# Operand addresses of TensorE, the gate weights' transposes, and the last expert's token numbers

**Trace summary.** How to read it: one execution, slowest core, us unless ns; L and a number is a source line. 1 busy time by engine, 2 the same in 40 slices (tenths; PEclk the granted TensorE clock), 3 DMA queues, 4 the chain that set the end, 5 groups by cost and what they waited for, 6 DMA issues and landing times.

```text
span 1022.5 us, 14581 instructions
## 1 busy us (share of the span) xinstructions
PE 1009.2 (99%) x4716; PEld 838.0 (82%) x4716; DVE 696.6 (68%) x961; ACT 608.0 (59%) x1084; POOL 497.5 (49%) x422
## 2 busy tenths in 40 slices
PE   8999999999999999999999999999999999999997
PEld 7788888888888888888888888788888888888885
DVE  4786577678576678575668576876667776666773
ACT  3336464356453355454345456488888788888774
POOL 0073356465366364365374578624445434445434
PEclk9999999999999999999999999999999999999999
DMA  7640011412251302252311144699999999999983
GB/s 213 230 94 1 22 62 52 144 35 76 67 186 63 144 28 66 73 186 73 124 42 52 62 138 151 221 274 266 247 262 258 271 262 273 256 256 274 256 231 42
DMA packets 181785, 154.12 MB, mean 151 GB/s; under 512 B 94936, under 2 KB 145624, under 8 KB 180456
## 3 DMA queue, kind: packets, MB, share of 16 engines
q1 hardware_dynamic: 171336, 126.19, 42.4%
q0 software_dynamic: 10400, 27.31, 10.3%
HBM read 112.27 MB, written 41.21 MB: 150 GB/s over the span
## 4 chain that ended last, share of the span: by engine, by line
PE 88%; DVE 1%; ACT 1%; issue 1%; POOL 0%; POOLq 0%; ACTq 0%; DVEq 0%
PE ps L1339 23%; PE ps L1341 23%; PE ps L1340 23%; PE ps L1555 11%; PE ps L1561 6%; PE ps L1383 1%; ACT wu_hi L557 0%; DVE xr_part L947 0%; POOL out L1309 0%; DVE pT_lo L761 0%; PE ps L1490 0%; ACT relu L714 0%; PE ps L1483 0%; POOLq L62 0%; DVE xr L959 0%
## 5 line engine op out<-in xcount | busy, mean ns | idle before, releaser
L1300 POOL TENSOR_TENSOR h_lo<-hsq,h_hi 128x512 fp32r<-128x512 f32 x64 | 83.2, 1299 | 189.9 <-ACT hsq L720 189.9
L1555 PE MATMUL ps<-xe,wu_hi 128*128 128x512 f32 x512 | 173.7, 397 | 0.3 <-DVE xe L1066 0.3
L761 DVE TENSOR_TENSOR wu_lo<-w_raw,wu_hi 128x1024 fp32r<-128x1024 f32 x128 | 152.4, 1221 | 13.1 <-ACT wu_hi L557 13.0
L599 ACT ACTIVATE ps<-prob_t 32x256 f32<-32x256 f32 x356 | 134.8, 379 | 22.3 <-DVE prob_t L998 18.0
L557 ACT ACTIVATE wu_hi<-w_raw 128x1024 fp32r<-128x1024 f32 x128 | 130.2, 1051 | 0.0
L1561 PE MATMUL ps<-xe,wu_lo 128*128 128x256 f32 x512 | 123.0, 281 | 0.0
L633 ACT ACTIVATE prob<-ps,neg_max 128x1024 f32<-128x1024 f32 x32 | 35.8, 1117 | 140.6 <-DVE neg_max L991 140.6
L1561 PEld LDWEIGHTS ps<-xe,wu_lo 128*128 128x128 f32 x512 | 96.8, 189 | 10.8
L1339 PE MATMUL ps<-xT_hi,z_hi 128*128 128x512 f32 x256 | 100.0, 391 | 0.1
L1339 PE MATMUL ps<-v_hi,pT_hi 128*128 128x512 f32 x256 | 100.1, 391 | 0.0
L1339 PE MATMUL ps<-wu_hi,h_hi 128*128 128x512 f32 x256 | 99.8, 390 | 0.1
(11 more groups left out here) (196 smaller groups left out, 2340.3 us busy)
## 6 DMA issues: line engine op xcount, KB each, us to landing
w_raw<-in_L_cond_w_key SPq DMA_DIRECT2D x64, 512.0 KB, 7.6
w_raw<-in_L_cond_w_value SPq DMA_DIRECT2D x64, 512.0 KB, 5.9
g_row<-gate_slots SPq DMA_DIRECT2D x16, 514.0 KB, 5.4
x<-in_x SPq DMA_DIRECT2D x4, 2048.0 KB, 9.5
out<-x SPq DMA_DIRECT2D x4, 2048.0 KB, 7.9
xrow<-xk_slots SPq DMA_DIRECT2D x64, 128.0 KB, 6.0
gate_rows<-xr SPq DMA_DIRECT2D x25, 256.0 KB, 2.0
xr<-gate_rows SPq DMA_DIRECT2D x100, 64.0 KB, 2.0
```

The lines of the kernel that those rows point to most:

```text
L599: op = nc.scalar.activation(out, in_, ACT.Copy)
L761: tt(out, in_, hi_part.bitcast(F32), ALU.subtract).then_inc(done, 1)
L1300: tt(h_lo[:, 2 * g:2 * g + 2, :].rearrange("p f n -> p (f n)"), hsq[:, g % 2, :], h_hi[:, 2 * g:2 * g + 2, :].rearrange("p f n -> p (f n)" ...
L1555: return nc.tensor.matmul(both, wu_hi[:, g, at:at + P], xe[:, c, :, :].rearrange("p k n -> p (k n)"), start=start, stop=stop)
```

**Timings so far.**

| | us |
|---|---|
| time, median of 3 runs | 1022.15 (1021.89 to 1022.51) |
| the profiled execution: its own time | 1024.24 |
| its span | 1022.5 |
| TensorE matmuls busy (4716 instructions) | 1009.2 |
| TensorE weight loads busy | 838.0 |
| VectorE busy | 696.6 |
| ScalarE busy | 608.0 |
| GpSimd busy | 497.5 |

**Task.**

```python
Q1 = X1e @ Wq1 + bq1;  K1 = X1e @ Wk1 + bk1        # X1e: cond, the same row for every token
Q2 = X2 @ Wq2 + bq2;   K2 = X2 @ Wk2 + bk2
V = concat(X1e, X2) @ Wv + bv
A = softmax(Q2 K2^T * s) - alpha * softmax(Q1 K1^T * s)
x = x + A @ V
...
xprev = concat(cond, x[:, :-1]);  dxprev = xprev - x
xk = x + dxprev * time_maa_k;     xr = x + dxprev * time_maa_r
e_idx = token_ids * 5099 % 16     # first 256 tokens of each expert are kept
h = square(relu(expert_in @ w_key));  y = (h @ w_value)[slot]
x = x + sigmoid(xr @ w_recept^T) * y
```

**Modification.** Three paddings move the tiles that follow them in SBUF. VectorE transposes the gate's matrix (loaded in blocks by four DMAs) in TensorE's place; in batch 0, for query tiles 1 to 6, ScalarE does 8 of the 16 block moves instead of 12 and VectorE's shifted rows come later. The last expert's token numbers are taken before the scatters of the expert ahead of it.

```diff
+        sb("to_sums", [P, 24], F32)                 # ahead of dx_lo / dx
...
+        sb("to_weights", [P, 24], F32)              # ahead of wrT_hi
...
-        sb("to_units", [P, 5 * DC * D - RAW * 2 * D - CT * GW], F32)
+        sb("to_units", [P, 5 * DC * D - RAW * 2 * D - CT * GW - 4], F32)   # ahead of wu_hi
...
+        def no_gate(b, i):
+            return b == 0 and 0 < i < J - 1
...
-            return 8 if i == 0 or ends(b, i) else ACT_MOVES
+            return 8 if i == 0 or ends(b, i) or no_gate(b, i) else ACT_MOVES
...
-            sp.dma_start(wr_raw[:], A["w_recept"].rearrange("(c p) d -> p c d", p=P)).then_inc(ld_wr, 16)
+            rows = A["w_recept"].rearrange("(s k) (a m) -> a k s m", k=32, a=4)
+            for a in range(4):
+                sp.dma_start(wr_raw[32 * a:32 * a + 32, :, :].rearrange("k c d -> k (c d)").rearrange(
+                    "k (s m) -> k s m", m=P), rows[a]).then_inc(ld_wr, 16)
...
+            def wr_transpose(g):                     # VectorE
+                if g == 0:
+                    dve.wait_ge(ld_wr, 64)
+                    dve.wait_ge(row_ok, 1)
+                elif g >= 2:
+                    dve.wait_ge(wr_lo, g - 1)
+                nc.vector.transpose(wr_bank(g).rearrange("p (s k) -> p s k", k=32),
+                                    wr_raw[:].rearrange("p c d -> p (c d)").rearrange(
+                                        "p (s i c) -> p c s i", c=DC, i=32)[:, g]).then_inc(wr_done, 1)
...
-                    if i and s + 2 >= LAG and s < NT - 2 and not ends(b, i):
+                    if i and s + 2 >= LAG and s < NT - 2 and not ends(b, i) and not no_gate(b, i):
                         shifted_rows(s + 2 - LAG)
...
+                    if s + 2 >= LAG and no_gate(b, i):
+                        shifted_rows(s + 2 - LAG)
...
                     if b == 0 and i in WR_AT:
-                        wr_split(2 * WR_AT.index(i))
-                        wr_split(2 * WR_AT.index(i) + 1)
+                        for g in range(2):
+                            wr_transpose(2 * WR_AT.index(i) + g)
+                        for g in range(2):
+                            wr_split(2 * WR_AT.index(i) + g)
...
+            def last_expert(e, par):                 # GpSimd
+                hidden(e)
+                take_ids(e, par)
+                add_y(e - 1, 1 - par)
...
-            with pool.Fori(2, E, 2) as e:
+            with pool.Fori(2, E - 2, 2) as e:
                 expert(e, 0)
                 expert(e + 1, 1)
+            expert(E - 2, 0)
+            last_expert(E - 1, 1)
             add_y(E - 1, 1)
...
-            def wr_transposes(g):                    # TensorE
...
-                    if b == 0 and i in WR_AT:
-                        wr_transposes(2 * WR_AT.index(i))
-                        wr_transposes(2 * WR_AT.index(i) + 1)
```

More of the change, by code:

```diff
@@ L1474, in mean_row @@
                 nc.tensor.matmul(row_ps, mean_w[:], dx_lo[:], start=False, stop=True).then_inc(row_done, 1)
-            def wr_transposes(g):
[L1477 to L1484, removed]
             def transpose_xr(n):
```

**After the run.** New time over old: 1.0067, so slower.

| | before | after |
|---|---|---|
| time, median | 1022.16 us (1021.89 to 1022.51, 4 runs) | 1029.26 us (1027.52 to 1030.15, 4 runs) |
| ratio, 95% interval | | 1.0067 [1.0055, 1.0079] |
| the profiled execution: its own time, span | 1024.24, 1022.5 us | 1027.52, 1025.5 us |
| TensorE busy, matmuls | 1009.2 us, 4716 | 1005.9 us, 4700 |
| VectorE busy | 696.6 us | 715.5 us |

The change makes the kernel 7.1 us slower. The two profiled spans are only 3.0 us apart because the first weights happened to land sooner in the later profile: VectorE's row maximum of query tile 1 of batch 0 starts at 73.24 us after and at 76.16 us before. In the eight traces of this document it starts between 73.24 and 76.16 us, and at 73.89 us in the kernel before with the late rows alone, which has no paddings, so that is not the change's doing.

The account below looks back on a forecast made before the run. TensorE, busy 1009 of 1022.5 us, was taken to set the time. Gains of 62 (alignment), 1.8 (transposes) and 0.7 us (tail) summed to 64 us; less 8 us deducted, the forecast was 966 us, range 955 to 1020.

Parts of the forecast that it names:

- the 33 cycles over in each matmul: Product matmuls: 13.8 ns each above 213.3 ns for 512 columns; alignment to 128 B was believed to remove most.
- The 62 us priced on it: Gain from aligned addresses: about 4,500 product matmuls times 13.8 ns.
- the 227.1 ns of the prediction: Time apiece of the 24 product matmuls from 300.00 to 305.45 us, against 213.3 ns for 512 columns.
- the prediction's own rival: Product matmuls: 33 cycles are a fixed weight-change cost whatever the address; about 1019.5 us; no separate chance given.
- That VectorE has slack in batch 0: Batch 0: VectorE can pay for four transposes and more moves while TensorE drops 16 transposes, saving 1.8 us.
- the 1.8 us that were to be saved: TensorE loses 16 transposes; eight fill 127.06 to 127.94 us, so two sets save 1.8 us.
- the way to end slower: No address gain, and VectorE's extra batch 0 work delays scores some 2 us over four steps: 1027 us; slower 0.08.
- The 0.7 us at the end: Tail: loading token numbers first spares VectorE's first weighing and the last scatter their waits, about 0.7 us.
- The deduction for the DMA: 640 to 1000 us: DMA share already 0.96; 6% less time would ask 272 instead of 256 GB/s; within 8 us.
- The same 8 us: Taken off the summed gain for the DMA limit and a possible TensorE wait for batch 0's softmax chain.

**Why the prediction was wrong.**

The prediction was 966 us, 56 us faster; measured were 1029.26 us, 7.1 us slower.

**The main cause of the measured outcome** is one that the prediction did not price: in batch 0 VectorE's three passes for the gate's rows were moved behind the evacuation of the values, in query tiles 5 and 6. That evacuation also releases GpSimd, so the two engines now stream through SBUF at the same time, and VectorE's passes take 4.63 instead of 2.49 us, right ahead of the row maximum that everything waits for. With this one move undone in the changed kernel the time was 1021.56 us; made alone in the kernel before it gave 1032.3 us; with the move kept and only GpSimd held back until the passes were done it was 1024.19 us. So in the changed kernel about 5 us are the collision, and 2 to 3 us go with the place in the queue. In the kernel before, where ScalarE does more of the block moves and comes later, it is the other way round: the late place adds 4.9 us of waits for ScalarE in these two tiles, and the passes grow by 3.1 us. TensorE stood idle 7.7 us between 140 and 180 us. Its matmuls then started 0.43 us apart from 169.73 to 172.29 us, at a granted clock of 0.50, the 1.2 GHz level, after it had stood still from 165 to 168.9 us; that is 0.2 us more for each of some eight matmuls. The Trainium skill, "SBUF — State Buffer", section "Who interferes with whom", says that a VectorE instruction with two SBUF inputs contends with a GpSimd instruction that reads SBUF. The traces agree: the passes with both inputs in SBUF grew (0.69 to 1.67 us), GpSimd's too (1.29 to 1.77 us), and the split pT_lo, which reads PSUM, stayed at 1.29 us for two.

**The step that failed first, and by the most: that the 33 cycles over in each matmul come from the address.** The 62 us priced on it were nearly all of the forecast gain. With all large operands at multiples of 128 B the spacing is 226.5 ns, and it was 226.5 ns before; the 227.1 ns of the prediction counted one longer step beside the gate product. The argument compared two kinds of matmul: transposes that stream the aligned identity stood 104 ns apart, taken as two cycles a column with nothing over. But they differ in type, columns and mode too, so the comparison could not carry the address alone; and all large operands of the kernel before lay 64 B or 96 B past a multiple, so no matmul of this kind there could price the alignment. Of the prediction's own rival, a fixed cost of 33 cycles for changing weights, one half stands: the excess is there whatever the address. A fixed number of TensorE's cycles it is not. At a granted clock of 0.50 the matmuls started 427 ns apart, with aligned operands (169.73 to 172.29 us after the change) and with operands 64 B past a multiple (170.72 to 174.99 us in the kernel before with the late rows). That is 512 columns at 1.2 GHz with nothing over, where 32 cycles more would have made it 453 ns. What the 13 ns at full clock belong to stays open. What the paddings do touch among the large products is the gate product alone: its operands started 96 B and 64 B past a multiple, and it went from 233 to 226.7 ns. With the paddings alone the kernel took 1021.66 us, a ratio of 0.9988 [0.9978, 0.9997], about 1.2 us.

**That VectorE has slack in batch 0 to take the transposes and moves** failed too. Its share of the whole span, 68%, says little about tiles 5 and 6: from one maximum to the next it was busy 8.6 of 10.88 us before, and 1.3 us of the rest are its wait for the exponentials that the maximum itself starts, so about 1 us was free. With the late rows undone, TensorE's transposes gone and everything else of the change in place, TensorE still waits 2.6 us for the probabilities' low part, and the 1.8 us that were to be saved do not show: 1021.56 us, no better than the 1021.66 us of the paddings alone. That VectorE is late for the scores was named as the way to end slower, at 1027 us. The direction was right, but the size was right by luck: the reason was given as the added work, and with the transposes back on TensorE the kernel still took 1028.65 us, while the late rows without any added work took 1032.3 us.

**The 0.7 us at the end**, for loading the last expert's token numbers first, measured 0.04 us: from the last matmul's start to the last scatter's it is 1.98 us, where it was 2.02 us. The first weighing did come sooner relative to its matmuls, but the last scatter had hardly waited for the one ahead of it: it starts 0.80 us after its own rows are weighed after the change and 0.84 us before it, and those rows wait for the last matmul.

**The deduction for the DMA**, which expected it to hold back a faster stage of the experts, had nothing to act on: that stage took the same 354.7 us at the same 256 GB/s. The same 8 us were also to cover a wait of TensorE for the softmax chain of batch 0. That wait came, 7.7 us long, but by the late rows.

**What to carry to other kernels.**

Moving work "off the critical moment" on VectorE also moves it relative to GpSimd: look in the timeline at which instruction of VectorE ends GpSimd's wait, and keep VectorE's passes with two SBUF inputs out of the stretch behind it. Look also at which wait of VectorE the work filled where it stood. Before a gain is multiplied by thousands of matmuls, find two groups in the same trace that differ in that one property alone; here none of the large products lay at a multiple of 128 B, and one run with the paddings alone priced them. Where the trace has a stretch at the lower clock, see whether the excess is there too: a cost in cycles would double in time. A share of busy time over the span is no slack: read the idle time between two links of the chain at the very place where work is to be added.

**What the runs showed of the hardware.**

A float32r matmul of 512 columns with a weight load of its own starts every 226.5 ns at the 2.4 GHz level, 13 ns above its columns at one a cycle, whether both operands begin 0, 64 or 96 B past a multiple of 128 B. At the 1.2 GHz level (granted clock 0.50) it starts every 427 ns, its columns alone. The Trainium skill, "TensorE: Matmul & The Clock Gate", section "Wait — 56ns, not 53.3ns?", gives 215.7 ns for back-to-back matmuls of 512 columns; no stretch of these runs came that low. Where the stationary operand began at 96 B and the streamed one at 64 B past a multiple of 128 B (the gate product), it took 233 ns at full clock; which of the two addresses, or their difference, makes it was not separated.
